# W2 multiplied in fp32 from the ring in four column groups, without a split of it, and chunk 0's dense work dealt anew

**Profile.** The page is one execution under the profiler, slowest core; times in us unless marked ns, Lnnn a source line. Parts: engine busy times, 40 slices in busy tenths (PEclk is TensorE's granted clock), DMA queues, the critical chain, the costliest instruction groups (busy, mean ns, idle before and its releaser), DMA issues.

```text
span 1310.0 us, 49303 instructions
## 1 busy us (share of the span) xinstructions
PE 1258.5 (96%) x20280; PEld 1021.1 (78%) x20280; DVE 990.0 (76%) x3723; ACT 701.6 (54%) x2497; POOL 288.9 (22%) x525
## 2 busy tenths in 40 slices
PE   6698989999999999999999999999999999999996
PEld 6264578888888888888888888888888888888764
DVE  6679757777777878787878787777778787877664
ACT  4566635555555555555555555555555555555542
POOL 1000012222222222222222222222222222222111
PEclk6798889999999999999999999999999999999998
DMA  7888720121212122121312121212121221102022
GB/s 256 227 290 279 203 33 10 27 38 31 35 27 35 27 35 35 27 43 19 51 19 45 24 43 27 38 31 35 27 34 27 35 35 27 27 3 35 2 35 34
DMA packets 292271, 75.63 MB, mean 58 GB/s; under 512 B 273072, under 2 KB 273088, under 8 KB 292048
## 3 DMA queue, kind: packets, MB, share of 16 engines
q1 hardware_dynamic: 285680, 71.89, 24.7%
q10 hardware_dynamic: 6368, 0.60, 0.4%
HBM read 55.68 MB, written 16.78 MB: 55 GB/s over the span
## 4 chain that ended last, share of the span: by engine, by line
PE 85%; ACT 2%; DVE 2%; issue 0%; POOL 0%; DVEq 0%; POOLq 0%; ACTq 0%
PE bulk L928 43%; PE rec L944 31%; PE bulk L917 5%; PE bulk L931 5%; ACT hf L593 1%; PE bulk L907 1%; DVE z L804 1%; ACT rec L534 1%; PE rec L894 0%; POOL wx_s L462 0%; DVE work L774 0%; DVE wx_s L689 0%; ACT wx_s L583 0%; DVE hs L812 0%; DVE hs L809 0%
## 5 line engine op out<-in xcount | busy, mean ns | idle before, releaser
L944 PEld LDWEIGHTS rec<-hs,wh_s 128*128 128x128 f16 x16352 | 442.5, 96 | 129.0 <-DVE hs L812 126.4
L593 ACT ACTIVATE hf<-z,scl 128x32 f32<-128x32 f32 x1024 | 273.8, 315 | 482.4 <-DVE z L804 478.2
L944 PE MATMUL rec<-hs,wh_s 128*128 128x32 f16 x16352 | 493.2, 177 | 7.3 <-ACT rec L534 7.3
L469 POOL TENSOR_TENSOR work<-work,hf 128x64 f32<-128x64 f32 x512 | 278.4, 544 | 842.7 <-DVE hs L812 842.7
L804 DVE TENSOR_REDUCE z<-rec 128x32 f32<-128x96 f32 x1022 | 231.0, 256 | 111.1 <-PE rec L944 97.7
L809 DVE TENSOR_SCALAR hs<-hf 128x32 f16<-128x32 f32 x1024 | 181.5, 177 | 106.2 <-ACT hf L593 106.2
L812 DVE SCALAR_TENSOR_TENSOR hs<-hf,hs 128x32 f16<-128x32 f32 x1024 | 197.2, 193 | 35.3
L928 PE MATMUL bulk<-act_x,down_s 128*128 128x512 f32 x768 | 217.4, 406 | 2.1 <-ACT mid_s L556 2.1
L928 PE MATMUL bulk<-mid_s,up_s 128*128 128x512 f32 x768 | 218.8, 408 | 0.0
L928 PE MATMUL bulk<-act_s,wx_s 128*128 128x512 f32 x768 | 208.8, 409 | 3.5 <-POOL wx_s L462 3.5
L534 ACT ACTIVATE rec<-work 128x32 f32<-128x32 f32 x1022 | 183.7, 210 | 0.0
(11 more groups left out here) (121 smaller groups left out, 971.4 us busy)
## 6 DMA issues: line engine op xcount, KB each, us to landing
work<-in_L_cond_W_dram SPq DMA_DIRECT2D x33, 1024.0 KB, 6.1
work<-in_x_dram SPq DMA_DIRECT2D x256, 64.0 KB, 3.4
out_dram<-work SPq DMA_DIRECT2D x248, 64.0 KB, 2.4
work<-in_L_cond_Wh_dram SPq DMA_DIRECT2D x1, 1024.0 KB, 5.4
work<-in_L_cond_base_up_dram SPq DMA_DIRECT2D x1, 1024.0 KB, 10.7
work<-in_L_cond_base_down_dram SPq DMA_DIRECT2D x1, 1024.0 KB, 13.2
work<-in_L_cond_Wx_dram SPq DMA_DIRECT2D x1, 1024.0 KB, 7.6
out_dram<-work ACTq DMA_DIRECT2D x8, 64.0 KB, 3.2
```

What stands on the lines that cost most here:

```text
L469: nc.gpsimd.tensor_tensor(xs, xs, hf[:, t % 4], ALU.add).then_inc(sum_done, 1)
L593: nc.scalar.activation(hf[:, t % 4, half], z[:, half], ACT.Tanh, scale=inv).then_inc(tanh_done, 1)
L944: last = nc.tensor.matmul(R[fo][:, m, 0:PARTS, :], wh_s[:, q, k, n * P:(n + 1) * P], hs[:, k, :, :], start=(m == k == q == 0), stop=(k == ...
```

**Old kernel.**

| | before |
|---|---|
| median of 3 runs | 1312.95 us (1311.94 to 1314.33) |
| profiled execution, its time | 1311.74 us |
| its span | 1310.0 us |
| granted TensorE clock, mean | 0.972 |
| TensorE (PE) busy in the span | 1258.5 us, 96% |
| VectorE (DVE) busy | 990.0 us, 76% |
| ScalarE (ACT) busy | 701.6 us, 54% |
| chain that ended last, the recurrence's products (line 944) | 31% |
| chain that ended last, the dense products (line 928) | 43% |
| moved by DMA in the first 192 us | 41.88 MB, 218 GB/s |

**Computes.**

```python
mu = jnp.mean(ada_emb, axis=-1, keepdims=True)
var = jnp.mean(jnp.square(ada_emb - mu), axis=-1, keepdims=True)
c = (ada_emb - mu) / jnp.sqrt(var + LN_EPS) * ln_gamma + ln_beta
h = jax.nn.gelu(c @ W1 + bias1, approximate=False)          # (16, 512)
w = h @ W2 + bias2                                          # W2 is (512, 16384): 32 MB
a1, b1, a2, b2 = [t.reshape(B, D, R) for t in jnp.split(w, 4, axis=-1)]   # R = 8
u = jnp.einsum('btd,bdr->btr', x, a2)
mid = jnp.einsum('btd,dl->btl', x, base_down) + jnp.einsum('btr,blr->btl', u, b2)
mid = jax.nn.gelu(mid, approximate=False)
v = jnp.einsum('blr,btl->btr', b1, mid)
out = jnp.einsum('btl,kl->btk', mid, base_up) + jnp.einsum('bkr,btr->btk', a1, v)
x = x + (x + out)
# second layer, h0 = the condition
xW = jnp.einsum('ntd,dh->nth', x, Wx) + b
next_h = jnp.tanh(xw_t + prev_h @ Wh)                       # scanned over 512 steps
return x + hs
```

**Modification.** Each W2 slice is now half of the contraction (two of four k tiles) of a full tile of 1,024 columns, and TensorE multiplies it in fp32 straight from the ring: the columns j, j+4, j+8, ... go to partitions 32j to 32j+31 of the result, with h repeated to 32 columns. The two splits of W2 and of h are gone, a tile is turned by two 128x128 transposes instead of eight of 32 partitions, and the bias is added to the transposed tile directly. Ring entries and the place of Wx among them, the place of Wh, the banks, the first state, and the slots of chunk 0 are changed with it. The low part of down and of Wx is taken by VectorE instead of GpSimd. The recurrence and the later chunks' slots stay.

```diff
-            for n, (src, dst) in enumerate(((down_f, down_s), (wx_f, wx_s))):
-                pool.wait_ge(w_hi, n + 1)
-                nc.gpsimd.tensor_tensor(dst[:, LO], src, dst[:, HI].bitcast(F32), ALU.subtract).then_inc(w_split, 1)
...
-            def w2_high(n):
-
-                arrived(act, W2_ENTRY + n)
-                if w2_prev[n] >= 0:
-                    act.wait_ge(row_hi, w2_prev[n] + 1)
-                    act.wait_ge(w2_lo, w2_prev[n] + 1)
-                nc.scalar.copy(w2_s[n][:, HI].rearrange("p k n -> p (k n)"), w2_raw(n)).then_inc(w2_hi, 1)
...
-                h1 = bulk[:, 1, m * B:(m + 1) * B]
-                nc.scalar.activation(hT[:, m, :], h1, ACT.Gelu, bias=vT[:, 2, m:m + 1])
-                last = nc.scalar.activation(h_s[:, m, HI, :], h1, ACT.Gelu, bias=vT[:, 2, m:m + 1])
+                for r in range(REPS):
+                    last = nc.scalar.activation(h_rep[:, m, :, r, :], bulk[:, BANK_W1, m * B:(m + 1) * B].rearrange(
+                        "p (g b) -> p g b", g=GROUPS), ACT.Gelu, bias=vT[:, 2, m:m + 1])
...
-                act.wait_ge(row_mm, n + 1)
-                if n >= 4:
-                    act.wait_ge(fac_mm, n // 2 - 1)
-                nc.scalar.copy(wrow[:, n // 2 % 2, n % 2 * 512:n % 2 * 512 + 512],
-                               bulk[0:2 * B, BANK_ROW + n % 2, :]).then_inc(row_done, 1)
+                act.wait_ge(row_mm, 2 * n + 2)
+                if n >= 2:
+                    act.wait_ge(fac_mm, n - 1)
+                nc.scalar.copy(wrow[:, n % 2, :], bulk[:, BANK_ROW + n % 2, 0:WCOLS]).then_inc(row_done, 1)
...
-            def w2_low(n):
-
-                dve.wait_ge(w2_hi, n + 1)
-                if w2_prev[n] >= 0:
-                    dve.wait_ge(row_mm, w2_prev[n] + 1)
-                dst = w2_s[n].rearrange("p s k n -> p s (k n)")
-                nc.vector.tensor_tensor(dst[:, LO], w2_raw(n), dst[:, HI].bitcast(F32),
-                                        ALU.subtract).then_inc(w2_lo, 1)
+            def split_weight(n, src, dst):
+
+                dve.wait_ge(w_hi, n + 1)
+                nc.vector.tensor_tensor(dst[:, LO], src, dst[:, HI].bitcast(F32), ALU.subtract).then_inc(w_split, 1)
...
-                nc.vector.tensor_reduce(fsum[:], rec[:, n % 2, 0:RANK * 2 * B].rearrange(
-                    "p (r s b) -> p r b s", r=RANK, s=2), AX.X, ALU.add).then_inc(fsum_done, 1)
...
+                nc.vector.tensor_tensor(out, sums, bias, ALU.add).then_inc(fac_done, 1)
...
-                wv = wrow[:, n % 2, :].rearrange("b (d r) -> b d r", r=RANK)
-                for r in range(RANK):
-                    last = nc.tensor.transpose(rec[:, n % 2, r * 2 * B:(r + 1) * 2 * B], wv[:, :, r],
-                                               ident[0:2 * B, 0:2 * B])
+                wv = wrow[:, n % 2, :].rearrange("p (d s) -> p d s", s=RANK // COLG)
+                for r in range(RANK // COLG):
+                    last = nc.tensor.transpose(rec[:, n % 2, r * P:(r + 1) * P], wv[:, :, r], ident[:])
                 last.then_inc(fac_mm, 1)
 
-            def row(n):
-
-                for part, ready, done in ((HI, w2_hi, row_hi), (LO, w2_lo, row_mm)):
-                    pe.wait_ge(ready, n + 1)
...
-                    for k in range(KT):
-                        last = nc.tensor.matmul(bulk[0:2 * B, BANK_ROW + n % 2, :], h_s[:, k].rearrange("p s b -> p (s b)"),
-                                                w2_s[n][:, part, k, :], start=(part == HI and k == 0),
-                                                stop=(part == LO and k == KT - 1))
-                    last.then_inc(done, 1)
+            def row(i):
+
+
+                n, half = i // 2, i % 2
+                if i == 0:
+                    pe.wait_ge(hT_done, 1)
+                if n >= 2 and half == 0:
+                    pe.wait_ge(row_done, n - 1)
+                arrived(pe, w2_entry(i))
+                raw = work[:, w2_entry(i) % RING, :].rearrange("p (k m j) -> p k m j", k=HK, j=COLG)
+                for k in range(HK):
+                    for j in range(COLG):
+                        last = nc.tensor.matmul(bulk[j * SQ:(j + 1) * SQ, BANK_ROW + n % 2, 0:WCOLS],
+                                                h_rep[:, half * HK + k].rearrange("p g e b -> p (g e b)"), raw[:, k, :, j],
+                                                start=(half == k == 0), stop=(half == 1 and k == HK - 1),
+                                                skip_group_check=True)
+                last.then_inc(row_mm, 1)
...
-            for i in range(STREAM):
+            for i in range(STREAM + 1):
                 if i < HALVES:
                     row(i)
-                if i % 2 and 0 <= i // 2 - 1 <= LAST:
+                if i % 2 == 0 and 0 <= i // 2 - 1 <= LAST:
                     spread(i // 2 - 1)
-                if i % 2 == 0 and 0 <= i // 2 - 2 <= LAST and W2_TILES[i // 2 - 2][0] in (0, 3):
-                    turn(i // 2 - 2)
-                for r in PE_FILL.get(i, ()):
-                    dense_slot(0, r)
+                if i % 2 and 0 <= i // 2 - 1 <= LAST and W2_TILES[i // 2 - 1][0] in (0, 3):
+                    turn(i // 2 - 1)
...
+                dense_slot(0, i)
...
-            run_chunks(dense_slot, chunk)
+            run_chunks(dense_slot, chunk, range(FIRST_SLOT, 0))
```

The slots of chunk 0, and where the rounding and the low part of Wx stand:

```diff
-STREAM = 39
...
-WH_HI_AT, WH_LO_AT, WX_HI_AT = 0, 1, 35
+STREAM = 40
+UP3_AT, STATE_AT, SCALE_AT = 1, 1, 2
+WH_HI_AT, WH_LO_AT = 2, 3
+WX_HI_AT, WX_LO_AT = 28, 29
+NEXT_ACT = {35: range(-21, -9), 39: range(-9, 0)}
+NEXT_DVE = {35: range(-21, -9), 39: range(-9, 0)}
...
-        WX_ENTRY = HALVES + 2
+        WX_ENTRY = HALVES + 2 - 4
...
+        FIRST = {"u": (10,) * KT, "v": (25,) * KT,
+                 "mid": at_slots(first_items(KT), (7, 8, 9, 11, 13, 14, 17, 19, 21), (6, 6, 6, 6, 6, 6, 12, 12, 4)),
+                 "out": at_slots(first_items(KT), (23, 24, 26, 26, 27, 28, 30, 32, 33, 34, 36),
+                                 (6, 6, 6, 6, 6, 6, 4, 4, 4, 12, 4)),
+                 "xw": at_slots(first_xw_items(KT), (33, 35, 37, 37, 38, 38, 39, 39), (6,) * 8),
...
```

More of the change, by code:

```diff
@@ L38 @@
 BANK_ROW = 4
-BANK_UP = (4, 5, 2, 3)
+BANK_UP = (3, 2, 1, 3)
+BANK_COND = 5
+BANK_W1 = 4
+BANK_SCALE = 0
+COLG = 4
 BANK_IDLE = 0
@@ L65, in first_items, with first_xw_items, part @@
     return items + [(kt - 1, g, -1 - w) for g in range(GROUPS) for w in (HI, LO)]
+def first_xw_items(kt):
+    def part(pair, k):
+        return [(m, k, p) for m in pair for p in range(len(PASSES))]
+    early, late = (0, 1), (2, 3)
+    items = [it for pair in (early, late) for k in range(kt - 1) for it in part(pair, k)]
+    return items + part(early, kt - 1) + part(late, kt - 1)
 def dense_items(kt, rank):
@@ L125, in build @@
     HALVES = 2 * 4 * KT
+    HK = KT // 2
+    WCOLS = W2C // COLG
     assert COLS == 512 and GB * RANK * REPS == P and NC % 2 == 0 and KT == 4 and TC == 32
@@ L187, in build @@
         bs = sb("bs", [P, KT])
-        w2_s = [(act_s, mid_s, wx_s)[n % 3] if n < 18 else (act_s, wx_s)[n % 2] for n in range(HALVES)]
-        w2_prev = [max([m for m in range(n) if w2_s[m] is w2_s[n]], default=-1) for n in range(HALVES)]
         w1_f = work[:, RING, :].rearrange("p (k n) -> p k n", k=KT)
-        wrow = sb("wrow", [2 * B, 2, W2C])
+        wrow = sb("wrow", [P, 2, WCOLS])
         cn = gel[0:B]
@@ L233, in build @@
         hT_done = sem("hT_done")
+        z0_done = sem("z0_done")
         up_tr = sem("up_tr")
@@ L357, in cuts, with follow @@
             return {first + n: range(a, e) for n, (a, e) in enumerate(zip((0,) + at, at))}
-        STEADY = {"u": U_SLOT, "v": V_SLOT, "mid": plan(True, *MID_SLOTS), "out": plan(True, *OUT_SLOTS),
[L360 to L364, removed]
+        def follow(s, x1lo):
+            s["gel"] = [s["mid"][-1][m] for m in range(KT)]
+            s["mlo"] = [r + 1 for r in s["gel"]]
+            s["x1"] = [s["out"][-1][m] for m in range(KT)]
+            s["x1hi"] = [r + 1 for r in s["x1"]]
+            s["x1lo"] = x1lo
+            s["xwev"] = [s["xw"][-1][m] for m in range(KT)]
+            s["xt"], s["xhi"], s["xlo"] = XT_AT, XHI_AT, XLO_AT
+            for e in "uv":
+                s[e + "b"] = s[e][-1]
+                s[e + "a"], s[e + "sel"], s[e + "lo"] = [s[e][-1] + j for j in (1, 2, 3)]
+            return s
@@ new lines, in build, with at_slots @@
+        STEADY = {"u": U_SLOT, "v": V_SLOT, "mid": plan(True, *MID_SLOTS), "out": plan(True, *OUT_SLOTS),
+                  "xw": plan(False, *XW_SLOTS)}
+        STEADY = follow(STEADY, X1LO_SLOT)
+        def at_slots(items, slots, sizes):
+            by_slot, a = {}, 0
+            for r, size in zip(slots, sizes):
+                by_slot[r] = range(by_slot[r].start if r in by_slot else a, a + size)
+                a += size
+            assert a == len(items)
+            return stage_plan(items, by_slot)
@@ L372, in tile_at, with run_chunks @@
             return [m for m in range(KT) if at[m] == t]
```

(156 more changed lines are left out.)

99 lines of the change are left out of this document (42 added, 57 removed).

**Predicted.** Splits and TensorE were taken to bound the opening, then transfers and TensorE nearly balanced: last slice about 130 us, some 25 us more, recurrence near 157 us, 40 us earlier, 38 kept. Forecast 1275 us, 8 in 10 between 1258 and 1298.

**Effect.** The edit saved 3.1% of the run time.

The changed kernel takes 1273.52 us (1272.54 to 1275.12, four runs) against 1313.64 us for the kernel before beside it: a ratio of 0.9693, 95% interval 0.968 to 0.9705, or 40.1 us less.

What follows compares the result with a forecast made beforehand.

Steps and rivals of the forecast that it cites:

- That the splits, not the transfers, held the opening: Opening, before 197.74 us: W2's splits and TensorE, in turns, hold the ring; transfers at 218 GB/s are not the bound.
- The price of a slice's fp32 products: TensorE, each 1 MB W2 slice: 16 records, 2.1 us single file, 0.5 us four abreast, estimated 1.4 us; W2 products 45 us.
- Chunk 0's 144 dense products: TensorE in the opening: 0.30 us each, from 12.46 us for 42, so 43 us in the sum.
- The transposes: Opening, TensorE: the change removes six of eight transposes per tile; no time was given for those left.
- Transfers and TensorE nearly balanced: Opening: TensorE through at about 126 us, all bytes at 324 GB/s need 129 us.
- A start of 30 us: Beginning of the opening: some 30 us counted before TensorE's dense, rank and W2 products in the sum.
- The last slice used at about 130 us, then 25 us to the recurrence: End of the opening: last factors, rest of the out stage and 12.5 us of xw follow; recurrence begins near 157 us.
- The way to slower: W2 products: single file, columns streamed twice, 4.2 us a slice, 134 us in all, 1333 us; slower given 0.07.

**Why the prediction was right in its time, and where its sum was wrong.**

The forecast was 1275 us; 1273.5 us was measured. **The main cause is what was forecast: W2 no longer has to be split before TensorE may multiply it.** With the splits (rounding on ScalarE, subtraction on VectorE) put back as mere work for 25 of the 32 slices, and nothing else undone, the kernel took 1305.5 us: 32.0 of the 40.1 us were gone, and TensorE waited 24.4 us for VectorE again. From the other side, the kernel before with its split cut to an eighth took 1296.7 us, 17.2 us less. Neither figure is the splits' share itself. The first run gave them two buffers in turn, where the kernel before had three for 18 slices; in the second TensorE still waited 19.5 us for VectorE, of which 7.7 us was one wait for a split that was queued behind the transposes of x and that a shorter split did not shorten. How the gain divides between the splits' own length and such waits in the queue stays open.

The steps, one by one:

- **That the splits, not the transfers, held the opening.** Right, by the two runs above. Part of what that gave is TensorE's clock, which the forecast counted only as a loss: its mean over the stretch of W2's products rose from 0.86 to 0.96, and was 0.87 with the splits put back.
- **The price of a slice's fp32 products, taken as 1.4 us, between 0.5 us four abreast and 2.1 us in single file.** This is the term that was mis-sized: 1.92 us, or 61 us for 32 slices where the sum had 45. The four groups do run abreast: with all products in one group a slice took 7.32 us and the kernel 1435.6 us. But the bounds themselves were worked out from rounded products, 0.13 us for 256 neighbouring columns, and this change multiplies in fp32 and reads every fourth column. With neighbouring columns (and the results in other places) a slice took 1.00 us and the kernel 1257.5 us in one run: 0.25 us for four fp32 records abreast, twice the lower bound. The other 0.92 us a slice is what the layout of the moving operand, W2 as it streams through TensorE, cost, and nothing in the forecast allowed for it.
- **Chunk 0's 144 dense products at 0.30 us, 43 us in all.** Too dear by some 10 us: six of them take mostly 1.38 to 1.40 us on the changed kernel's chain, 0.23 us each, or 33 us, because TensorE stays at the full clock. The row used for the price, 42 products in 12.46 us, lay in a stretch with a mean granted clock of 0.77. This made up for two thirds of the step above.
- **The transposes.** They had no term in the sum: on the changed kernel's chain two that turn a tile take 0.43 us and two for a factor 0.37 us, some 10 us for 16 tiles and 8 factors.
- **Transfers and TensorE nearly balanced, all bytes needing 129 us at 324 GB/s.** Wrong. The 324 GB/s were what the ring asked for, not what it can do: with neighbouring columns, so with slices of 1.00 us, it moved 406 to 411 GB/s. From 60 to 130 us TensorE alone sets the pace of the changed kernel, busy 10 us in every 10 us.
- **A start of 30 us.** Too short for another reason. TensorE began W2 at 18.9 us, but chunk 0's 16 pieces of x stood ahead of the third slice in SyncE's queue, and TensorE waited 9.05 us for that slice, until 36.8 us. The ninth slice began only at 53.6 us. The whole lead of 10 us over the kernel before at the first product was down to 1.4 us at the third slice.
- **The last slice used at about 130 us, then 25 us to the recurrence.** Near: the last slice's products end at 134.2 us, and 26.0 us follow. The smaller part of the gain lies here. With Wx loaded last again the kernel took 1279.2 us, 5.7 us more, since its rounding and subtraction stand on the chain once more (4.1 us) and the products behind them run at a granted clock of 0.65; in the kernel before, GpSimd's 4.53 us of subtraction stood there.
- **The way to slower: single file, each record taking its columns twice, 4.2 us a slice and 1333 us.** The single file did not happen. It was under-priced: with one group, and every fourth column, it is 7.32 us a slice and 1435.6 us. The doubled record fits the 1.00 us of the neighbouring columns.

So the cause was right, and that the time came so close is in part luck. The last slice was forecast at about 130 us from the price of the transfers; it came at 132.2 us at TensorE's pace, because errors met: products 16 us dearer, transposes that were left out, dense work 10 us cheaper, a start that stalled. The tail was as forecast. What the two transposes for eight are worth alone (0.43 us on the chain against 0.99 us per tile before, so some 9 us for 16 tiles as an estimate) was not run by itself.

The Trainium skill's page TensorE: Matmul & The Clock Gate, Part 3, reports 2.38 times for three column groups side by side; this case's 3.8 times for four (7.32 us a slice with all products in one group, 1.92 us with four) agrees that such groups run abreast.

**What to carry to other kernels.**

A preparation step costs TensorE not only its own duration but also waits that the preparing engine has in its queue (7.7 us for one slice here); where the raw operand can be multiplied at the same TensorE price (1.92 against 1.84 us a slice here), the preparation can go. Before pricing such a product, look at how its moving operand lies in memory: at the full clock, neighbouring columns (1.00 us a slice) and every fourth column (1.92 us) differed by almost two to one. A transfer rate seen in a ring that is held by its consumer is no ceiling (324 GB/s before, 406 to 411 GB/s with the faster slices).

**What the runs showed of the hardware that was not expected.**

Reading every fourth fp32 column has a price that does not follow TensorE's clock. At a granted clock of 0.50 a slice's 16 records were busy 2.02 us strided and 1.96 us with neighbouring columns; at 1.00 they took 1.92 and 1.00 us. The full clock gave the strided products (every fourth column) next to nothing, and halved the others. The Trainium skill's page SBUF — State Buffer, section Door 1: The DMA port swizzle, says that memory is read in lines of 16 bytes and that at least two hits in a line are needed for full bandwidth; every fourth fp32 value is one hit per line, and the 1.92 against 1.00 us agrees. The same box counts a stride of four fp32 values as free; the 1.92 us differs from that, and the measurement decides. Other strides were not run, so the line as the cause is not shown.

The order in which the program names the column groups made hardly a difference: four records of one group in a row gave 1.95 to 2.00 us a slice and 1275.6 us, two in a row and then the next group gave 1.92 us and 1273.5 us. In both traces the records start in fours.
